# Attention steps with score and value units in twos, maxima of two heads in one instruction, and their rows moved by ScalarE and a DMA

## The chip, the cores and the metric

The kernel runs on the 8 cores of one Trainium2 chip. Each core works on one of eight batch elements and talks to no other. The time is the device time of the slowest core in microseconds (us). A core has five engines that run their own queues in order and meet at semaphores: TensorE (PE), VectorE (DVE), ScalarE (ACT), GpSimd (POOL) and SyncE (SP), which here only issues DMAs. TensorE writes to PSUM, eight banks of 512 float32 for each of 128 partitions.

## What is computed

A transformer block with adaptive layer norm on x (8, 1024, 256), in float32:

```
mod = (silu(c) @ wmod) -> sa, ca, ga, sb, cb, gb;  ga, gb kept at least 0.25 from zero
h = layernorm(x) * (1 + ca) + sa;  h = layernorm(h) * ln_scale + ln_bias
c_q = h @ w_down_q.T;  c_kv = h @ w_down_kv.T
q, k = rope(c_q @ w_up_q.T), rope(c_kv @ w_up_k.T);  v = c_kv @ w_up_v.T       16 heads of 64
attn = softmax(q k.T / 8) v;  x = x + ga * (attn @ w_out.T + residual)
h = layernorm(x) * (1 + cb) + sb
ffn = gelu(h W1.T + scale * h m1.T + b1) W2.T + scale * (...) + b2,  m1, m2 made from tokens 1 to 16
x = x + gb * ffn
```

## The kernel before

The 16 heads are taken as 8 pairs, p = 0 to 7, one **step** each. Two heads lie side by side on the 128 partitions. The 1024 queries are two halves of 512 columns, the 1024 keys eight tiles of 128, so that a step has 16 **score units** i (half i // 8, key tile i % 8). A score unit is eight matmuls into two PSUM banks, one for each head: three products of float32 split into a high and a low part (L627, `T<-q_high,k_high` and two more), and one that subtracts each query's maximum (L629, `T<-mrows,spread`). ScalarE turns each bank into exponentials (L762, 256 in all) in a ring of eight buffers `Pt`. A **value unit** multiplies the two heads' exponentials with V and adds up in the output bank (L605, `O<-Pt,Vp`; four matmul records). GpSimd adds the exponentials up (L879, `acc`).

Between the units of step p TensorE does work for the next pair and for the one before, at places called slots (two for each score unit: slot 2i behind score unit i, slot 2i + 1 behind the value unit that follows it). The tables `STEP`, `FIRST` (step 0) and `LAST` (step 7) say what stands where:
- "max1" and "max2": **maxima units**. A product of the high parts alone (L445), into one bank for each head, which VectorE reduces to one maximum for each query (L1005, `mxp`). Units 0 to 7 belong to query half 0, 8 to 15 to half 1. Of the next pair ten are done in this step, six in its own.
- "rows1" and "rows2": when eight maxima units are reduced (L1009, `mx`), TensorE transposes them (L452) and VectorE writes them, through a diagonal mask, as rows (L1015, `mrows<-M,diag`) for L629.
- "rope": products for the next pair's q and k (L401) and VectorE's rotation of them (L988 to L992); ScalarE then makes the high part (L686) and VectorE the low one (L998, "low").
- "sum": the denominators of the pair before (L459), copied by VectorE (L1209). SyncE's `finish` brings them to 128 partitions (`cs`), VectorE inverts them (L1025, "invert"), and SyncE writes the inverse to DRAM and reads it back spread over the partitions (`rb`). "normalise": VectorE multiplies the pair's output by it (L1030).

PSUM is shared out as three banks M (maxima, rope, rows, sums), three T (scores) and two O (output, one for each half). `m_bank` and `t_bank` hand banks out in the order of the lists `m_order` and `t_order`: a unit waits until the unit three before it in its list has been read. Each engine's queue is written out in the order of these tables; no scheduler moves anything.

In step 7 TensorE also begins the output projection (L469, "out"), transposes of the second norm (L479, "turn") and the products for the low-rank part (L487, "lora"), which wait for VectorE's `h_l`, `sodd` and `D_sb` (L1109, L1070, L1073). The feed-forward part follows.

Of the kernel before, what the change touches and what calls it, by code (L numbers as in the profile page):

```python
# [18 lines left out]
S, D = 1024, 256  # L19
H, DH = 16, 64  # L20
# [18 lines left out]
M_RING = T_RING = 3  # L39
# [9 lines left out]
V_EARLY, V_LATE, V_RATE = 4, 14, 100  # L49

MAX2 = [(slot, "max2", n) for n, slot in enumerate((1, 3, 5, 7, 9, 10), EARLY)]
MAX1 = [(slot, "max1", n) for n, slot in enumerate((15, 16, 18, 20, 21, 23, 24, 26, 29, 30))]
SUM = [(slot, "sum", n) for n, slot in enumerate((8, 11))]
ROPE = [(slot, "rope", n) for n, slot in enumerate((0, 2, 4, 6))]
LOW, INVERT, NORMALISE = ([(None, what, n) for n in range(count)]
                          for what, count in (("low", 2), ("invert", 1), ("normalise", 1)))
ROWS1, ROWS2 = [(28, "rows1", 0)], [(13, "rows2", 1)]
# [4 lines left out]
OWN = [(slot, "max2", n) for n, slot in enumerate((0, 1, 3, 5, 7, 9, 11, 12), MAXIMA // 2)]  # L64
FIRST = OWN[:2] + [(2, "rope", 0)] + OWN[2:3] + [(4, "rope", 1)] + OWN[3:4] + [(6, "rope", 2)] + OWN[4:5] + \
        [(8, "rope", 3)] + OWN[5:] + [(14, "rows2", 1)] + \
        [(slot, "v", n) for n, slot in enumerate((8, 11), V_LATE)]


LAST = [(n * 4 // 3, "max2", n + EARLY) for n in range(MAXIMA - EARLY)] + [(9, "rows2", 1), (11, "sum", 0), (11, "sum", 1)] + \  # L70
       [(19, "own_sum", 0), (22, "out", 0), (None, "norm", 0), (22, "out", 1), (24, "turn", 0), (None, "spread", 0),
        (30, "lora", 0), (31, "lora", 1)]
# [8 lines left out]
HIGH_AT = (7, 11)  # L81
# [3 lines left out]
ROOT_AT = (12,)  # L85
# [4 lines left out]
def step_items(p):  # L90

    if p == 0:
        return FIRST + [item for item in STEP if item[1] in ("low", "max1", "rows1")]
    return LAST if p == NP - 1 else STEP

# [16 lines left out]
def m_order():  # L112
    units = [("mod", 0, 0), ("mod", 0, 1), ("mod", 0, 2)]
    for half, first in ((0, range(1)), (1, range(1, 3))):
        units += [("c", kind, half) for kind in (1, 0)] + [(what, 0, n) for n in first for what in ("proj", "swap")]
    units += [("max", 0, n, h) for n in range(MAXIMA // 2) for h in range(2)] + [("rows", 0, 0)]
    for p in range(NP):
        for slot, what, n in step_items(p):
# [4 lines left out]
            elif slot is not None and what not in ("turn", "v"):  # L123
                units.append(m_unit(p, what, n))
# [1189 lines left out]
```

## Time and profile before

| | |
|---|---|
| runs | 550.83 us median of 3 (550.25 to 564.56) |
| the profiled execution | 552.18 us |
| its span on the slowest core, 6 | 550.3 us (cores: 539.2 to 550.3), 7568 instructions |
| busy, share of span | PE 93%, DVE 74%, POOL 58%, ACT 41%, weight loads 53% |
| first score product of the steps | 70.2, 119.3, 168.6, 218.0, 269.0, 319.9, 369.2, 418.6 us |

The span is what the profiler recorded between the first and the last instruction; 1.9 us of the execution lie around it. A matmul's record is longer than the interval to the next one, since matmuls overlap, so intervals between starts are what the sums need.

### The profile page before, as it was taken

What the parts mean: (1) busy time and instruction counts of PE and PEld (TensorE: products, weight loads), DVE (VectorE), ACT (ScalarE), POOL (GpSimd) and SP (SyncE); (2) the same over time, 40 slices, a digit from 0 to 9 for tenths busy, and PEclk for the clock granted to TensorE, in tenths of its full rate; (3) what the DMA queues carried; (4) which work ended last, traced back from release to release, by engine and by line L of the source; (5) the groups of instructions that cost most, each with busy time, mean ns of one, the idle gap of its engine ahead of it and who ended that gap; (6) DMA issues with size and microseconds to landing.
All of it is one profiled execution on the core that took longest, in us unless ns stands there. A gap on an engine that the chain in (4) does not pass through costs nothing.

```text
span 550.3 us, 7568 instructions; the slowest of 8 cores (539.2 to 550.3 us)
## 1 busy us (share of the span) xinstructions
PE 513.4 (93%) x2792; PEld 291.9 (53%) x2792; DVE 406.9 (74%) x645; ACT 223.1 (41%) x424; POOL 318.0 (58%) x157
## 2 busy tenths in 40 slices
PE   4897999999989998999999899989998989799997
PEld 4674454444435444544454354445444457288997
DVE  2777976868887787978687777879787784798742
ACT  1252544443443444345335434443443331253560
POOL 2355435975895698578568946985776861700000
PEclk8598999999999999999899999999999999799999
DMA  7400200010020011001000200100010500000001
GB/s 197 171 2 0 97 0 1 0 40 1 1 50 38 1 41 35 14 1 50 38 1 2 48 39 2 40 28 11 2 39 9 222 1 1 1 1 0 20 20 39
DMA packets 11347, 17.95 MB, mean 33 GB/s; under 512 B 4784, under 2 KB 8240, under 8 KB 10800
## 3 DMA queue, kind: packets, MB, share of 16 engines
q1 hardware_dynamic: 10624, 15.90, 9.2%
q10 hardware_dynamic: 688, 1.57, 1.0%
q8 instruction: 23, 0.38, 0.3%
q14 instruction: 12, 0.10, 0.1%
HBM read 12.13 MB, written 1.10 MB: 24 GB/s over the span
## 4 chain that ended last, share of the span: by engine, by line
PE 73%; DVE 18%; DMA 4%; issue 2%; ACT 1%; ACTq 0%; SPq 0%; DVEq 0%
PE O L605 18%; PE T L627 12%; PE M L401 9%; PE M L445 8%; PE M L469 5%; DVE mxp L1005 5%; PE T L494 4%; PE M L494 4%; PE T L629 4%; DVE VS L1030 4%; DMA VS<-in_w_mod 3%; DVE k_low L998 2%; PE M L459 2%; DVE mrows L1015 2%; PE T L428 2%
## 5 line engine op out<-in xcount | busy, mean ns | idle before, releaser
L879 POOL TENSOR_TENSOR acc<-acc,Pt 128x1024 f32<-128x1024 f32 x96 | 237.5, 2474 | 75.5 <-ACT Pt L762 69.0
L762 ACT ACTIVATE Pt<-T 128x512 f32<-128x512 f32 x256 | 139.6, 595 | 232.6 <-PE T L629 232.6
L1005 DVE TENSOR_REDUCE mxp<-M 128x1 f32<-128x512 f32 x256 | 161.9, 682 | 31.6 <-PE M L445 30.3
L605 PE MATMUL O<-Pt,Vp 128*64 128x512 f32 x512 | 139.1, 626 | 0.0
L445 PE MATMUL M<-k_high,q_high 64*128 64x512 f32 x256 | 66.7, 467 | 3.8 <-DVE mxp L1005 3.8
L445 PEld LDWEIGHTS M<-k_high,q_high 64*128 64x128 f32 x256 | 30.6, 186 | 65.3 <-issue 23.6
L879 POOL TENSOR_TENSOR acc<-Pt 128x1024 f32<-128x1024 f32 x16 | 38.1, 2381 | 44.6 <-ACT Pt L762 44.6
L627 PE MATMUL T<-q_high,k_high 64*128 64x512 f32 x256 | 59.6, 449 | 0.5 <-DVE mrows L1015 0.5
L627 PE MATMUL T<-q_low,k_high 64*128 64x512 f32 x256 | 52.4, 395 | 0.0
L627 PE MATMUL T<-q_high,k_low 64*128 64x512 f32 x256 | 52.3, 394 | 0.0
L629 PE MATMUL T<-mrows,spread 64*128 64x512 f32 x256 | 51.8, 390 | 0.0
L605 PEld LDWEIGHTS O<-Pt,Vp 128*64 128x64 f32 x512 | 26.0, 135 | 47.0 <-issue 35.6
L627 PEld LDWEIGHTS T<-q_high,k_high 64*128 64x128 f32 x256 | 24.6, 187 | 46.3 <-ACT Pt L762 25.2
L810 POOL TENSOR_TENSOR rstd<-ve,neg_half 128x4 f32<-128x4 f32 (+1 forms) x8 | 7.8, 972 | 61.8 <-DVE ve L911 61.8
L988 DVE TENSOR_TENSOR swapped<-M,cos_sin 128x512 f32<-128x512 f32 x28 | 19.3, 689 | 25.7 <-PE M L401 25.7
L1015 DVE TENSOR_TENSOR mrows<-M,diag 8x512 fp32r<-8x512 f32 x32 | 21.8, 680 | 16.9 <-PE M L452 16.7
L469 PE MATMUL M<-wo,VS 128*128 128x256 f32 x128 | 28.2, 380 | 1.8 <-DVE VS L1049 1.8
L629 PEld LDWEIGHTS T<-mrows,spread 64*128 64x128 f32 x256 | 25.7, 186 | 5.4
L627 PEld LDWEIGHTS T<-q_high,k_low 64*128 64x128 f32 x256 | 25.7, 186 | 5.3
L469 PEld LDWEIGHTS M<-wo,VS 128*128 128x128 f32 x128 | 24.2, 190 | 5.9 <-issue 2.7
L627 PEld LDWEIGHTS T<-q_low,k_high 64*128 64x128 f32 x256 | 25.8, 188 | 2.6
L1030 DVE TENSOR_TENSOR VS<-VS,rb 128x1024 f32<-128x1024 f32 x6 | 19.8, 3303 | 0.4 <-DMA rb<-inverse_sums 0.4
(167 smaller groups left out, 749.2 us busy)
## 6 DMA issues: line engine op xcount, KB each, us to landing
Vp<-VS SPq DMA_DIRECT2D x8, 512.0 KB, 2.9
rb<-inverse_sums SPq DMA_DIRECT2D x12, 256.0 KB, 3.9
w_sb<-in_w SPq DMA_DIRECT2D x2, 1024.0 KB, 10.5
xt<-in_x SPq DMA_DIRECT2D x2, 512.0 KB, 9.7
VS<-in_w_mod ACTq DMA_DIRECT2D x1, 1024.0 KB, 17.4
wp<-in_w_pair SPq DMA_DIRECT2D x8, 128.0 KB, 4.0
cos_sin<-in_rope SPq DMA_DIRECT2D x1, 1024.0 KB, 14.4
wo<-in_w_out SPq DMA_DIRECT2D x1, 1024.0 KB, 6.7
```

The source lines that it names most:

```text
L401: mm = pe.matmul(bank[:, :], weights(w, kind), (c_h, c_l)[m][:, kind, cols], start=(i == 0), stop=(i == len(PASSES) - 1))
L445: pe.matmul(bank[:, :], q_high[p % 2][head(h), t * P:(t + 1) * P], k_high[p % 2][head(h), half * HALF:(half + 1) * HALF], start=True, stop ...
L469: mm = pe.matmul(bank[:, t * D:(t + 1) * D], VS[:, f, (TPQ * q + t) * P:(TPQ * q + t + 1) * P], wo[:, f, :], start=(f == 0), stop=(f == NP ...
L494: mm = pe.matmul(bank[:, cols], of(weights[w], k), of(moving[m], k), start=(k == 0 and i == 0), stop=(k == n - 1 and i == len(PASSES) - 1))
L605: mm = pe.matmul(OB[half][DH * h:DH * h + DH, :], Vp[u][:, k, DH * h:DH * h + DH], Pt[:, (2 * i + h) % P_RING, :], start=(k == 0), stop=(k ...
L627: pe.matmul(banks[h][:, :], keys[head(h), kk], queries[head(h), q], start=(n == 0), stop=False)
L629: pe.matmul(banks[h][:, :], spread[head(h), :], mrows[head(h), q], start=False, stop=True)\
L762: act.activation(Pt[:, j % P_RING, :], bank[:, :], ACT.Exp, scale=SCALE).then_inc(t_used, 1)
L879: pool.tensor_tensor(sl, Pt[:, before:before + 2, :] if k == 1 else sl, Pt[:, j % P_RING:j % P_RING + 2, :], ALU.add).then_inc(add_done, 1)
L1005: dve.tensor_reduce(mxp[:, part, at, m % 2:m % 2 + 1], filled("max", p, n, h)[:, :], AX.X, ALU.max)\
L1015: wrote = dve.tensor_tensor(mrows[DH * h:DH * h + NT, part * HALF:(part + 1) * HALF] .rearrange("t (a n) -> t a n", n=P), bank[0:NT, 0:P]. ...
L1030: dve.tensor_tensor(VS[:, p, :], VS[:, p, :], rb[:, :], ALU.mult).then_inc(norm_done, 1)
```

## The change

Score units go in pairs. Four slots belong to a pair (a "batch"): slot 0 behind its first score unit, slots 1 and 2 behind its second, slot 3 behind the two value units that follow, which are those of the batch before. The last two value units of a step move behind the first score pair of the next step. One function `scores` takes the place of the loop's body, and the tables are written anew. PSUM becomes four banks M, three T and one O. Both banks of a maxima unit lie side by side and are reduced by one instruction. The transposed maxima go to a T bank; ScalarE copies them to `top` with the sign turned, and two DMAs on its own queue lay them out in one row for each head. The sums of pairs 0 to 5 also go to T banks and are copied by ScalarE.

```diff
-M_RING = T_RING = 3
+M_RING, T_RING = 4, 3
...
-STEP = ROPE[:1] + MAX2[:1] + ROPE[1:2] + MAX2[1:2] + ROPE[2:3] + MAX2[2:3] + ROPE[3:] + MAX2[3:4] + SUM[:1] + \
-       MAX2[4:] + SUM[1:] + ROWS2 + LOW[:1] + MAX1[:2] + LOW[1:] + MAX1[2:3] + INVERT + MAX1[3:6] + \
-       MAX1[6:7] + NORMALISE + MAX1[7:8] + ROWS1 + MAX1[8:]
...
+MAX1 = [(slot, "max1", n) for n, slot in enumerate((15, 16, 16, 20, 20, 23, 24, 24, 28, 28))]
...
+ROWS1, ROWS2 = [(30, "rows1", 0)], [(10, "rows2", 1)]
+STEP = MAX2[:2] + ROPE[:1] + SUM[:1] + MAX2[2:4] + ROPE[1:2] + SUM[1:] + MAX2[4:] + ROPE[2:3] + ROWS2 + ROPE[3:] + \
+       LOW[:1] + MAX1[:1] + LOW[1:] + INVERT + MAX1[1:3] + NORMALISE + MAX1[3:] + ROWS1
...
+LAST = [(slot, "max2", n) for n, slot in enumerate((0, 0, 3, 4, 4, 8), EARLY)] + \
+       [(10, "rows2", 1), (10, "sum", 0), (14, "sum", 1), (22, "own_sum", 0), (26, "out", 0), (None, "norm", 0),
+        (26, "out", 1), (30, "turn", 0), (None, "spread", 0), (31, "lora", 0), (31, "lora", 1)]
...
-        MB = [ctx.enter_context(nc.psum_tensor(f"M{i}", [P, HALF], f32)) for i in range(M_RING)]
+        M = ctx.enter_context(nc.psum_tensor("M", [P, M_RING, HALF], f32))
+        MB = [M[:, i, :] for i in range(M_RING)]
...
-        OB = [ctx.enter_context(nc.psum_tensor(f"O{i}", [P, HALF], f32)) for i in range(2)]
+        OB = ctx.enter_context(nc.psum_tensor("O", [P, HALF], f32))
...
+                    if k == 0:
+
+                        pe.wait_ge(rows_in, 32 * (2 * p + half + 1))
...
+                for batch in range(NT):
+                    for slot in range(4):
+                        if slot < 2:
+                            scores(2 * batch + slot)
+                        elif slot == 3 and (p or batch):
+
+                            for i in range(2 * batch - 2, 2 * batch):
+                                values(*((p, i) if batch else (p - 1, i + 2 * NT)))
                         for at, what, n in units:
-                            if at == 2 * i + slot:
+                            if at == 4 * batch + slot:
                                 work(what, n)
...
+            def take_rows(p, half):
+
+                bank = filled("rows", p, half)
+                if p == 0 and half == 0:
+                    act.wait_ge(const_set, 3)
+                if p:
+                    act.wait_ge(rows_in, 32 * (2 * p + half - 1))
+                act.activation(top[:, half, :], bank[0:NT, 0:P], ACT.Copy, scale=-1.0).then_inc(t_used, 1)
+                act.wait_ge(t_used, T_AT["rows", p, half] + 1)
+                for h in range(2):
+                    act.dma_start(mrows[DH * h:DH * h + 1, half * HALF:(half + 1) * HALF].bitcast(f32),
+                                  top[TPH * h:TPH * (h + 1), half, :].bitcast(f32)).then_inc(rows_in, 16)
...
-                for h in range(2):
-                    at = h * TPH + m // 2
-                    dve.tensor_reduce(mxp[:, part, at, m % 2:m % 2 + 1], filled("max", p, n, h)[:, :], AX.X, ALU.max)\
-                        .then_inc(m_used, 1)
+                filled("max", p, n, 1)
+                first = M_AT["max", p, n, 0] % M_RING
+                dve.tensor_reduce(mxp[:, part, m // 2:NT:TPH, m % 2], M[:, first:first + 2, :], AX.X, ALU.max)\
+                    .then_inc(m_used, 2)
```

The order on VectorE in the second half of a middle step. `k_low` and `q_low` are the low parts of the next pair, `rc` the reciprocal, `VS<-VS,rb` the normalisation, `mx` the end of the half's maxima. Before:

```order
L998 TENSOR_TENSOR k_low<-rot,k_high 128x1024
L1005 TENSOR_REDUCE mxp<-M 128x1 x4
L998 TENSOR_TENSOR q_low<-rot,q_high 128x1024
L1005 TENSOR_REDUCE mxp<-M 128x1 x2
L1025 RECIPROCAL rc<-cs 128x16
L1005 TENSOR_REDUCE mxp<-M 128x1 x8
L1030 TENSOR_TENSOR VS<-VS,rb 128x1024
L1005 TENSOR_REDUCE mxp<-M 128x1 x2
L1009 TENSOR_REDUCE mx<-mxp 128x8
L1015 TENSOR_TENSOR mrows<-M,diag 8x512 x2
```

And in the changed kernel:

```order
L1048 TENSOR_TENSOR k_low<-rot,k_high 128x1024
L1055 TENSOR_REDUCE mxp<-M 128x2
L1048 TENSOR_TENSOR q_low<-rot,q_high 128x1024
L1063 RECIPROCAL rc<-cs 128x16
L1055 TENSOR_REDUCE mxp<-M 128x2 x2
L1068 TENSOR_TENSOR VS<-VS,rb 128x1024
L1055 TENSOR_REDUCE mxp<-M 128x2 x5
L1059 TENSOR_REDUCE mx<-mxp 128x8
L1055 TENSOR_REDUCE mxp<-M 128x2 x4
```

The normalisation stood behind seven of the ten maxima units of the next pair (two instructions each) and stands behind three (one each); the rows are gone.

TensorE at the same place, from the value pair of batch 3 to the score unit behind the value pair of batch 4 (L657 are values, L460 maxima, L622 and L627 scores):

```order
L657 MATMUL O<-Pt,Vp 64x512 x4
L460 MATMUL M<-k_high,q_high 128x512 x2
L622 MATMUL T<-q_high,k_high 128x512 x2
L622 MATMUL T<-q_low,k_high 128x512 x2
L622 MATMUL T<-q_high,k_low 128x512 x2
L627 MATMUL T<-mrows,spread 128x512 x2
L460 MATMUL M<-k_high,q_high 128x512 x4
L622 MATMUL T<-q_high,k_high 128x512 x2
L622 MATMUL T<-q_low,k_high 128x512 x2
L622 MATMUL T<-q_high,k_low 128x512 x2
L627 MATMUL T<-mrows,spread 128x512 x2
L657 MATMUL O<-Pt,Vp 64x512 x4
```

Before, a value unit stood between any two score units; now two maxima units, one or none stand there.

ScalarE at the turn of a step in the changed kernel (before, these places held exponentials and the output's copy alone; L808 are exponentials, L742 and L745 the rows, L752 the sums, L733 the output):

```order
L808 ACTIVATE Pt<-T 128x512 x5
L742 ACTIVATE top<-T 8x128
L745 DMA mrows<-top 1x4x128 x2
L808 ACTIVATE Pt<-T 128x512 x4
L752 ACTIVATE sums<-T 128x512
L733 ACTIVATE VS<-O 128x512
L808 ACTIVATE Pt<-T 128x512 x4
L752 ACTIVATE sums<-T 128x512
```

The rows stand behind the step's last exponential, and their DMAs on ScalarE's queue ahead of the next step's first.

## Rows read from the trace of the kernel before

**Rows 1.** The page's part 1, busy us (share of the span) xinstructions:

```profile
PE 513.4 (93%) x2792; PEld 291.9 (53%) x2792; DVE 406.9 (74%) x645; ACT 223.1 (41%) x424; POOL 318.0 (58%) x157
```

**Rows 2.** Windows, two steps: length, then PE, PEld, DVE, ACT, POOL, clock, DMA:

```profile
169.80:219.20 49.40, 47.47 (x261) 22.99 (x259) 39.16 (x56) 21.08 (x40) 36.23 (x17) 1.00 0.09 25
219.20:270.10 50.90, 48.95 (x261) 23.31 (x259) 39.23 (x56) 21.07 (x40) 36.17 (x17) 0.97 0.08 24
```

**Rows 3.** Waits from 119.3 to 418.6 us: us in total, times, longest:

```profile
PE M L452 <- DVE mx L1009: 9.4, 6, 1.6
...
PE M L445 <- DVE mxp L1005: 2.3, 6, 0.4
```

**Rows 4.** Timeline of TensorE in step 7: start, us, line, operation:

```profile
438.02 1.08 PE L605 MATMUL O<-Pt,Vp 128*64 128x512 f32 x4
439.03 0.51 PE L627 MATMUL T<-q_high,k_high 64*128 64x512 f32 x2
...
439.83 0.39 PE L629 MATMUL T<-mrows,spread 64*128 64x512 f32 x2
440.15 1.08 PE L605 MATMUL O<-Pt,Vp 128*64 128x512 f32 x4
```

**Rows 5.** Timeline of ScalarE at the same place:

```profile
440.26 1.08 ACT L762 ACTIVATE Pt<-T 128x512 f32<-128x512 f32 x2 [1.05 <-PE T L629]
```

**Rows 6.** Timeline of TensorE at the end of a middle step:

```profile
215.43 0.40 PE L629 MATMUL T<-mrows,spread 64*128 64x512 f32 x2
215.68 0.49 PE L445 MATMUL M<-k_high,q_high 64*128 64x512 f32 x2
216.10 1.99 PE L605 MATMUL O<-Pt,Vp 128*64 128x512 f32 x8
218.02 0.50 PE L627 MATMUL T<-q_high,k_high 64*128 64x512 f32 x2
```

**Rows 7.** The exponentials by their line: ns min/median/max, first and last start:

```profile
L762 ACT ACTIVATE Pt<-T x256: 577/597/635, 71.4 to 473.0; 128x512 f32<-128x512 f32 x128
```

**Rows 8.** The page's part 5, the rows of maxima: busy, mean ns, idle before:

```profile
L1015 DVE TENSOR_TENSOR mrows<-M,diag 8x512 fp32r<-8x512 f32 x32 | 21.8, 680 | 16.9 <-PE M L452 16.7
```

**Rows 9.** Timeline of VectorE in the second half of a middle step:

```profile
247.80 1.31 DVE L998 TENSOR_TENSOR q_low<-rot,q_high 128x1024 fp32r<-128x1024 f32 x1
...
250.24 0.24 DVE L1025 RECIPROCAL rc<-cs 128x16 f32<-128x16 f32 x1
...
257.62 3.38 DVE L1030 TENSOR_TENSOR VS<-VS,rb 128x1024 f32<-128x1024 f32 x1
```

**Rows 10.** Timeline of SyncE's queue in the same step: two issues of rb:

```profile
252.38 1.12 SPq L318 DMA_DIRECT2D rb<-inverse_sums  x2
```

**Rows 11.** The page's part 6: KB each, median us from issue to landing:

```profile
cs<-sums SPq DMA_DIRECT2D x12, 4.0 KB, 2.0
inverse_sums<-rc SPq DMA_DIRECT2D x12, 4.0 KB, 1.5
```

**Rows 12.** The tile rb, its DMAs:

```profile
DMA to landing us min/median/max: 3.5/3.9/4.4
```

**Rows 13.** The chain that ended last, from 296 to 316 us: start, us:

```profile
301.25 0.17 DVE rc L1025
...
309.01 2.92 DVE VS L1030
```

**Rows 14.** Timeline of TensorE in step 7:

```profile
418.62 0.50 PE L627 MATMUL T<-q_high,k_high 64*128 64x512 f32 x2
...
449.32 14.05 PE L469 MATMUL M<-wo,VS 128*128 128x256 f32 x64 [1.84 <-DVE VS L1049]
...
465.43 0.66 PE L479 MATMUL T<-ident,n2buf 128*128 128x128 f32 x4
...
476.46 2.04 PE L487 MATMUL M<-D_sb,ones 128*128 128x512 f32 x2 [3.97 <-DVE D_sb L1073]
```

**Rows 15.** Windows, the stretch with that wait (columns as in rows 2):

```profile
474.00:482.00 8.00, 5.54 (x10) 1.45 (x12) 5.59 (x7) 0.00 (x0) 4.37 (x2) 0.57 0.00 0
```

More of the change, by code:

```diff
@@ L64 @@
[L64 to L72, printed above, removed]
+ROWS1, ROWS2 = [(30, "rows1", 0)], [(10, "rows2", 1)]
@@ L94, in step_items, with own_place, taken_by_act @@
     return LAST if p == NP - 1 else STEP
+def own_place(p, slot):
+    return slot // 2 if slot % 4 == 0 else slot // 4 * 2 + 1
+def taken_by_act(what, p):
+    return what in ("turn", "v", "rows1", "rows2") or what == "sum" and p < NP - 1
 def m_unit(p, what, n):
@@ L122, in m_order @@
                 units += [(product, p + 1, n) for product in ("swap", "proj")]
-            elif slot is not None and what not in ("turn", "v"):
+            elif slot is not None and not taken_by_act(what, p):
                 units.append(m_unit(p, what, n))
@@ L136, in t_order @@
             units += [("score", p, 2 * i + h) for h in range(2)]
-            units += [("v", *V_UNITS[n]) if what == "v" else ("turn", 0, n)
-                      for slot, what, n in step_items(p) if what in ("turn", "v") and slot // 2 == i]
+            units += [("v", *V_UNITS[n]) if what == "v" else ("turn", 0, n) if what == "turn" else m_unit(p, what, n)
+                      for slot, what, n in step_items(p) if taken_by_act(what, p) and own_place(p, slot) == i]
     for what, q in TAIL:
@@ L146 @@
 M_AT, T_AT = ({unit: n for n, unit in enumerate(units)} for units in (M_UNITS, T_UNITS))
+assert all(at % 2 == 0 for unit, at in M_AT.items() if unit[0] == "max" and unit[3] == 0)
 assert len(M_AT) == len(M_UNITS) and len(T_AT) == len(T_UNITS)
+for step in range(NP):
+    places = [slot for slot, _, _ in step_items(step) if slot is not None]
+    assert places == sorted(places), (step, places)
 HALVES = [range(half * TPH, (half + 1) * TPH) for half in range(NHALF)]
@@ L308, in finish @@
             def finish(p):
-                sp.wait_ge(m_used, M_AT["sum", p, 1] + 1)
+                sp.wait_ge(t_used, T_AT["sum", p, 1] + 1)
                 for h in range(2):
@@ L634, in step, with values @@
                         for at, what, n in units:
-                            if at == 2 * i + slot:
+                            if at == 4 * batch + slot:
                                 work(what, n)
-                values(2 * NT - 1)
+            def values(p, i):
+                u, half, k = p % 2, i // NT, i % NT
+                pe.wait_ge(t_used, T_AT["score", p, 2 * i + 1] + 1)
+                if k == 0 and p + half > 0:
+                    pe.wait_ge(o_used, 2 * p + half)
+                if i == 0:
+                    pe.wait_ge(v_in[u], 16 * (p // 2 + 1))
+                for h in range(2):
+                    mm = pe.matmul(OB[DH * h:DH * h + DH, :], Vp[u][:, k, DH * h:DH * h + DH],
+                                   Pt[:, (2 * i + h) % P_RING, :], start=(k == 0), stop=(k == NT - 1))
+                mm.then_inc(pv_done, 1)
@@ L639, in _ @@
             for p in range(NP):
                 step(p)
+            for i in range(2 * NT - 2, 2 * NT):
+                values(NP - 1, i)
             for what, n in TAIL:
```

127 lines of the change are left out of this document (53 added, 74 removed).

## The prediction, made before the changed kernel was run

> **What bounds the kernel now.** I read the page's busy shares first, then the granted clocks, the windows over one step, and last the waits and the timelines inside a step. The busy shares [rows 1] say that TensorE is at work for 93% of the span and the next engine, VectorE, for 74%. The windows of single steps [rows 2] say the same from closer by: an undisturbed step takes 49.4 us, TensorE is busy for 47.5 of them, VectorE for 39.2, GpSimd for 36.2, ScalarE for 21.1. The step beside it took 50.9 us, with a granted clock of 0.97. So the seven steps between the first score and the last are paced by TensorE's queue, and a change counts by what it does to the intervals between TensorE's instructions. In six of the seven steps that queue stands still only twice for long [rows 3]: once for the maxima of a half (mx), 9.4 us over six steps, and once for a maximum that VectorE has not read yet, 2.3 us. That is 2.0 us a step; with 0.1 that I estimate for the slower start behind each pause, 2.2. The profiled execution took 552.2 us with a span of 550.3; the median of the runs shown is 550.8, so sums from the profile are taken as changes against 551.
>
> **Part 1: score and value units in twos.** In the plain alternation of one score unit and one value unit [rows 4] a round takes 2.13 us (438.02 to 440.15): 1.01 for the values, 0.80 from the first score product to the last, 0.32 to the next values. Two rounds are 4.26. Two value units in a row take 1.92 [rows 6]. Without waits the paired order would be 0.80 + 0.23 + 0.80 + 0.32 + 1.92 = 4.07, a gain of 0.2 a pair. But the score banks stay three, and a score unit takes two: the second head of the second unit needs the bank that the first head of the first unit leaves. ScalarE starts to read 0.43 us after the last product is issued [rows 4, 5] and one exponential takes 0.60 [rows 7]. With 0.05 for the semaphore TensorE may go on 1.08 us after that product, where it now has 1.01 us of values in between that hide this. The pair is then 0.80 + 1.08 + 0.80 + 0.32 + 1.92 = 4.92. Maxima units put into the gap are free up to 0.85 us; today one costs 0.35 (0.25 to it and 0.42 behind it, where the way without it is 0.32) [rows 6]. A step has 16 maxima units, of which 12 lie in the gap and 4 outside. Now: 8 x 4.26 + 16 x 0.35 = 39.7. Then: 8 x 4.92 + 4 x 0.35 = 40.8. That is 1.1 lost. Rope and sum units already stood beside value units before, so some switches that the 4.26 counts as removed were not paid there; I put the loss at 1.5 (0.8 to 2.2).
>
> **Part 2: maxima of both heads in one instruction, rows and sums off VectorE.** VectorE loses four row instructions of 0.68 a step [rows 8], two copies of about as much and a start for each of 16 merged maxima: some 5 us a step. It doesn't pace the step, so this pays only where TensorE waits for it: the 2.2 us of the two stalls above go.
>
> **Part 3: the rows of maxima by ScalarE and a DMA.** Now TensorE's transposes are followed by two value units and VectorE's rows. In the changed order the last unit of a step is the transpose of half 0 of the next pair, then two value units (1.92), then the first score unit, whose last product waits for the DMA. ScalarE finishes the step's last two exponentials 1.6 us after their product, copies the rows (not in the trace; the nearest rows are exponentials of 0.60 for 512 columns, so 0.2 to 0.6, I take 0.25), and issues two DMAs at 0.56 each, as SyncE's pair of 1.12 [rows 10]; a DMA as small, cs, takes 2.0 from issue to landing [rows 11]. 1.6 + 0.3 + 0.56 + 2.0 = 4.5 us after that product. TensorE arrives at its own last product after 0.3 + 0.2 + 1.92 + 0.8 = 3.2. So 1.3 us of a new wait each step (0.5 to 2.2). The other half has two pairs of units between and is hidden. The copies of the sums on ScalarE (2 x 0.6) and the four DMA issues (2.2) fit into its idle half; on SyncE the sums' own DMAs start earlier than today.
>
> **Part 4: what the new order does to the normalisation.** VectorE takes its queue in order. Today four maxima units, eight instructions, stand between the reciprocal and the normalisation; in the new order two stand there, and five behind it. The normalisation waits for rb, which SyncE fetches over DRAM after the reciprocal. The reciprocal ended at 250.48 [rows 9]; the second rb transfer was issued at about 252.94 [rows 10] and such a one takes 3.9 [rows 12], so rb was there at about 256.9, 6.4 after. Another step shows 7.6 (301.42 to 309.01) [rows 13]. I take 6.8. The normalisation itself takes 3.4 [rows 9], with GpSimd at work.
> Behind it TensorE is held by the ring: four banks are two maxima units. Count from T, the issue of the first maxima unit of the next pair (slot 15), to the unit at slot 23, which needs the bank of the unit behind the normalisation. By VectorE: 0.5 to its start, 1.2 (two heads), 1.3 q_low [rows 9], 0.25 reciprocal, 6.8, 3.4, 1.2 for one maximum, 0.1: T + 14.7 (14.2 to 15.7). By TensorE: slot 15 to 23 holds four score units and two value pairs, 2 x 4.92 + 0.3 = 10.1. It stands still for 4.6 us, and once more 0.5 when it needs the second maximum behind it: 5.2 in all (4.1 to 6.1). Today this very wait shows up as the 1.6 us before the transposes; VectorE's 5 us less work don't help, since it idles before the normalisation.
> The page DMA: Bandwidth & Descriptors of the Trainium skill (section Anatomy of one DMA) gives a DMA about 2.0 us fixed plus its bytes over 436 GB/s. By that the two hops, 4 KB and 256 KB, would be an estimated 4.6 us and not 6.8, and the hold 3.0; the trace's own landings speak against it here.
> An idle stretch of 4.0 us before the products of L487 [rows 14] was followed by a clock at 0.57 of full over 8 us [rows 15]: half speed, 1.2 GHz, for most of it. A hold of 4.6 should do the same. In the half-speed row the loss is at most 0.43 x 8 = 3.4 us, less what falls into the idle time; the smallest drop, in [rows 2], cost 1.5. I take 1.5 a step (0 to 3).
>
> **Part 5: the ends.** Before the first score the rows of pair 0 cost a DMA in place of VectorE's 1.4; products of v hide it: +0.2. Step 0 has no normalisation, but the wait for banks: -0.4. In the last step out moves from slot 22 to 26, behind 13 score units and not 11, and each pair has an empty gap; I count 36.9 us to the first out product, against 30.7 (418.62 to 449.32) [rows 14], the first taken from the cadence above: 5 pairs of units with two sum units, maxima, the row wait and one half pair. Between out and turn stand now two value and two score units, not one each (+2.8). From turn to L487 VectorE's chain of h_l, sodd and D_sb takes 11.0 [rows 14], and only one value pair covers it. End: +9 (5 to 12).
>
> **The sum.** A step: +1.5 - 2.2 + 1.3 + 5.2 + 1.5 = +7.3 on 49.4, so 56.7. The steps with a normalisation are six: 340.2 us, against 299.3 in the trace (four of 49.4 and two of 50.9): +41. With +0.2 - 0.4 + 9: +50. I forecast **601 us**, between 586 and 615 if the hold is there.
>
> **The rivals.**
> A, the forecast: the normalisation holds the maxima ring. For it speaks that today VectorE reaches the normalisation only about 0.7 us after rb lands, with four units of maxima in between, and two of them are now taken away. Chance 0.70.
> B, the hold isn't there: the reciprocal is reached earlier, or rb lands within the time that TensorE takes from slot 15 to 23. It decides at 4.6 us: so much earlier rb must be there. Six steps of 49.4 + 1.5 - 2.2 + 1.3 = 50.0 make +1, the ends +7 to +9: 559 (552 to 566). Against it: the reciprocal stands behind the first maximum of slot 15 in VectorE's queue. 0.15.
> C, the two hops are short, as by the page named in part 4: the shortest landings, 1.5 [rows 11] and 3.5 [rows 12], make 5.0; the hold is 3.4 and the drop of the clock rarer: 6 x 55 = 330, +31 and +9: 588 (578 to 592). This lies inside the range of A and counts as slower. 0.07.
> D, faster: answers between engines are quicker than the rows say, so that neither the score banks nor the ring hold TensorE. Place: the second unit of each pair, and slot 23. It decides at 0.46 us from the last product to the free bank, where the rows give 1.08. The pair is then 4.07, a step 49.4 - 2.2 - 8 x 0.85 + 1.5 + 1.3 = 43.2, and the time 551 - 40 + 6 = 517 (505 to 538). Against it: 0.43 and 0.60 are among the steadiest durations of the trace. 0.08.
>
> **How the numbers follow.** The range must hold 0.8: A and C from 578 up to 614, and B from 558 on, give about that; 558 to 614. Two per cent is about what a measurement of this kernel can tell from no change; 562 us is the bound. Slower by more: A, C and a third of B, 0.81. Within 2%: the rest of B, 0.10. Faster: D with a tail of B, 0.09.
>
> **What the changed profile would show.** An undisturbed step between two first scores of about 57 us. VectorE's normalisation with some 4 us of idle time before it, ended by the DMA of rb. TensorE waiting some 4.6 us for VectorE's maxima at the fifth or sixth unit of the next pair, with the granted clock down right behind it. Score products waiting about 0.4 to 0.85 us for ScalarE in every pair; the product of mrows at a step's start waiting some 1.3 us for a DMA; no wait for mx before the transposes. If rb turns out to be there before VectorE asks, A is wrong; if steps are under 49 us, the waits for the score banks are too.

## The result and the profile after

The changed kernel takes 590.33 us (median of 4 runs, 587.95 to 605.3), the kernel before 550.54 beside it (4 runs): a ratio of 1.071 (95% interval 1.067 to 1.074), slower. The profiled execution took 587.95 us with a span of 586.3 on its slowest core, 3. Some executions, one of these four too, were disturbed and pull a median up; ratios and steps are those of undisturbed ones.

The page's part 1 after, as [rows 1]:

```profile
PE 507.1 (86%) x2792; PEld 300.3 (51%) x2792; DVE 353.3 (60%) x473; ACT 234.1 (40%) x452; POOL 308.5 (53%) x157
```

VectorE lost 54 us of work, and TensorE's share of the span fell from 93% to 86%, with about the same work: it waits. The waits of TensorE over the whole span (us in total, times, longest), as [rows 3]:

```profile
PE M L460 <- DVE mxp L1055: 30.5, 17, 4.8
PE T L622 <- ACT Pt L808: 23.2, 47, 0.8
PE M L503 <- DVE D_sb L1111: 4.7, 1, 4.7
PE T L627 <- DMA mrows<-top: 4.7, 7, 1.2
```

The wait of the transposes for mx is gone. The waits for the score banks and for the rows' DMA are new, and the one for a maximum, at most 0.4 us in a middle step before, is up to 4.8 long. Where the longest sits, VectorE's timeline in one step says (as [rows 9]), followed by SyncE's:

```profile
257.07 1.23 DVE L1055 TENSOR_REDUCE mxp<-M 128x2 f32<-128x1024 f32 x1 [4.38 <-PE M L460]
258.21 1.64 DVE L1048 TENSOR_TENSOR q_low<-rot,q_high 128x1024 fp32r<-128x1024 f32 x1
259.78 0.24 DVE L1063 RECIPROCAL rc<-cs 128x16 f32<-128x16 f32 x1
259.94 2.28 DVE L1055 TENSOR_REDUCE mxp<-M 128x2 f32<-128x1024 f32 x2
266.87 3.08 DVE L1068 TENSOR_TENSOR VS<-VS,rb 128x1024 f32<-128x1024 f32 x1 [4.64 <-DMA rb<-inverse_sums]
269.87 3.48 DVE L1055 TENSOR_REDUCE mxp<-M 128x2 f32<-128x1024 f32 x3
```

```profile
260.05 0.80 SPq L330 DMA_DIRECT2D inverse_sums<-rc  x2
261.95 1.10 SPq L333 DMA_DIRECT2D rb<-inverse_sums  x2
```

From the end of the reciprocal (260.02) to the normalisation's start are 6.85 us, of which VectorE is idle for 4.64. TensorE at the same time:

```profile
264.73 1.94 PE L657 MATMUL O<-Pt,Vp 128*64 128x512 f32 x8
271.14 0.50 PE L460 MATMUL M<-k_high,q_high 64*128 64x512 f32 x2 [4.47 <-DVE mxp L1055]
271.48 0.40 PE L622 MATMUL T<-q_high,k_high 64*128 64x512 f32 x2
271.71 0.57 PE L622 MATMUL T<-q_low,k_high 64*128 64x512 f32 x2
272.08 0.63 PE L622 MATMUL T<-q_high,k_low 64*128 64x512 f32 x2
```

This is the maxima unit of slot 23. It starts 0.1 us after VectorE has read the first maximum behind the normalisation (269.87 + 1.2). Right behind the pause the intervals between products become longer. The windows show it: about one step (this core's own first scores are at 227.25 and 282.65), and the eight microseconds behind this pause (columns as in [rows 2]):

```profile
228.10:283.40 55.30, 47.18 (x260) 24.21 (x258) 33.01 (x34) 22.73 (x44) 34.92 (x17) 0.97 0.08 23
...
271.00:279.00 8.00, 7.86 (x42) 4.47 (x42) 4.88 (x6) 3.30 (x9) 3.67 (x2) 0.79 0.01 2
```

A granted clock of 0.79 over 8 us is 3.4 us at half speed, 1.2 GHz, and the rest at 2.4. First score products of the steps on this core: 67.1, 114.8, 170.7, 227.3, 282.7, 338.3, 394.7, 450.0 us; the six steps with a normalisation take 335.3 us, against 299.3. In four of them the clock is at half for some 3.4 us (0.97 over the step), in the two of 56.4 and 56.5 us for some 6.8 (0.94).

The step shown is only one of two kinds. The page's row of the normalisation (busy, mean ns, idle before) has a shorter instruction and a longer wait on average:

```profile
L1068 DVE TENSOR_TENSOR VS<-VS,rb 128x1024 f32<-128x1024 f32 x6 | 13.0, 2169 | 33.8 <-DMA rb<-inverse_sums 33.8
```

In the last three steps of core 3 SyncE could issue rb only 3.8 to 4.5 us after the reciprocal and not 1.9, rb was there after 8.4 to 9.1 us, and the normalisation took 1.2 to 1.6 us; TensorE's pauses are the same 4.5, once 4.8. What stays the same is the normalisation's end. In 41 of the 48 such steps of the eight cores it lies 9.9 to 10.0 us after the reciprocal's, wherever between 6.6 and 8.8 us it began. In the step shown one of GpSimd's additions runs from 266.53 to 268.87, the normalisation begins 0.34 us behind its start, and it ends 1.1 us behind its end; two more steps of this core end 1.1 behind an addition in the same way. So rb makes VectorE late, and in most steps GpSimd's addition decides by how much.

One step of another core, 6, is a natural dose. The normalisation began there in a gap of 0.14 us between two additions (the earlier ended at 207.15, the next began at 207.29). It took 1.23 us, and the addition behind it 3.31 and not 2.4:

```profile
207.16 1.23 DVE L1068 TENSOR_TENSOR VS<-VS,rb 128x1024 f32<-128x1024 f32 x1 [4.19 <-DMA rb<-inverse_sums]
```

```profile
209.57 0.50 PE L460 MATMUL M<-k_high,q_high 64*128 64x512 f32 x2 [2.16 <-DVE mxp L1055]
```

VectorE waited 0.45 us less for rb here and the normalisation is 1.85 shorter; the pause is 2.3 shorter, the clock stays up, and the step takes 52.2 us:

```profile
168.00:220.20 52.20, 45.74 (x260) 23.14 (x258) 31.06 (x34) 22.70 (x44) 36.06 (x16) 1.00 0.08 24
220.20:275.50 55.30, 47.14 (x260) 24.16 (x258) 33.26 (x34) 22.71 (x44) 35.34 (x16) 0.97 0.08 23
```

Of the 48 steps five are of this kind, with pauses of 2.2 to 2.3 us; the clock fell behind none of these, and behind each of the other 43 pauses, of 4.5 to 4.8.

The pair's other half, ScalarE's answer, and the rows' DMA, at the turn of a step on core 3:

```profile
282.65 0.50 PE L622 MATMUL T<-q_high,k_high 64*128 64x512 f32 x2
...
284.20 0.50 PE L627 MATMUL T<-mrows,spread 64*128 64x512 f32 x2 [0.59 <-DMA mrows<-top]
284.54 0.62 PE L460 MATMUL M<-k_high,q_high 64*128 64x512 f32 x4
285.48 0.50 PE L622 MATMUL T<-q_high,k_high 64*128 64x512 f32 x2 [0.31 <-ACT Pt L808]
```

```profile
281.62 0.25 ACT L742 ACTIVATE top<-T 8x128 fp32r<-8x128 f32 x1
281.90 1.20 ACTq L745 DMA_DIRECT2D mrows<-top  x2
```

### The profile page after: what moved, and what is told of

Same layout as the page of the kernel before. It is cut to its first block, busy times and chain, and to the rows that moved or that the text cites. A ratio compares the mean times of both kernels' runs of the same rounds, so it can differ in the third digit from the quotient of the medians.

```text
span 586.3 us, 7600 instructions; the slowest of 8 cores (578.5 to 586.3 us)
## 1 busy us (share of the span) xinstructions
PE 507.1 (86%) x2792; PEld 300.3 (51%) x2792; DVE 353.3 (60%) x473; ACT 234.1 (40%) x452; POOL 308.5 (53%) x157
## 4 chain that ended last, share of the span: by engine, by line
PE 67%; DMA 11%; ACT 6%; DVE 6%; issue 6%; ACTq 1%; SPq 1%; DVEq 0%
PE T L622 15%; PE O L657 14%; PE M L416 8%; ACT Pt L808 5%; PE T L627 5%; PE M L485 5%; DMA rb<-inverse_sums 4%; PE M L460 4%; PE T L510 4%; PE M L510 4%; DVE mxp L1055 4%; DMA inverse_sums<-rc 3%; DMA VS<-in_w_mod 2%; PE T L475 2%; DMA mrows<-top 2%
## 5 line engine op out<-in xcount | busy, mean ns | idle before, releaser
L929 POOL TENSOR_TENSOR acc<-acc,Pt 128x1024 f32<-128x1024 f32 x96 | 228.0, 2375 | 125.1 <-ACT Pt L808 117.6
L808 ACT ACTIVATE Pt<-T 128x512 f32<-128x512 f32 x256 | 139.6, 595 | 224.6 <-PE T L627 224.6
L1055 DVE TENSOR_REDUCE mxp<-M 128x2 f32<-128x1024 f32 x128 | 151.1, 1218 | 117.9 <-PE M L460 116.9
L657 PE MATMUL O<-Pt,Vp 128*64 128x512 f32 x512 | 124.0, 605 | 0.0
L622 PE MATMUL T<-q_high,k_high 64*128 64x512 f32 x256 | 62.5, 477 | 24.7 <-ACT Pt L808 23.2
L460 PE MATMUL M<-k_high,q_high 64*128 64x512 f32 x256 | 55.4, 462 | 30.5 <-DVE mxp L1055 30.5
L622 PEld LDWEIGHTS T<-q_high,k_high 64*128 64x128 f32 x256 | 26.8, 191 | 75.2 <-ACT Pt L808 54.8
L657 PEld LDWEIGHTS O<-Pt,Vp 128*64 128x64 f32 x512 | 32.7, 138 | 63.2 <-issue 58.4
L460 PEld LDWEIGHTS M<-k_high,q_high 64*128 64x128 f32 x256 | 26.3, 200 | 66.6 <-DVE mxp L1055 41.4
L627 PE MATMUL T<-mrows,spread 64*128 64x512 f32 x256 | 55.1, 410 | 4.7 <-DMA mrows<-top 4.7
L622 PE MATMUL T<-q_low,k_high 64*128 64x512 f32 x256 | 54.9, 409 | 0.0
L622 PE MATMUL T<-q_high,k_low 64*128 64x512 f32 x256 | 54.8, 407 | 0.0
L627 PEld LDWEIGHTS T<-mrows,spread 64*128 64x128 f32 x256 | 27.5, 194 | 11.5 <-DMA mrows<-top 7.8
L1068 DVE TENSOR_TENSOR VS<-VS,rb 128x1024 f32<-128x1024 f32 x6 | 13.0, 2169 | 33.8 <-DMA rb<-inverse_sums 33.8
L622 PEld LDWEIGHTS T<-q_high,k_low 64*128 64x128 f32 x256 | 27.4, 195 | 4.2
L622 PEld LDWEIGHTS T<-q_low,k_high 64*128 64x128 f32 x256 | 27.2, 195 | 1.5
L1042 DVE TENSOR_TENSOR rot<-M,swapped 128x512 f32<-128x512 f32 x28 | 19.4, 692 | 1.0
```

The source lines that it names most:

```text
L460: pe.matmul(bank[:, :], q_high[p % 2][head(h), t * P:(t + 1) * P], k_high[p % 2][head(h), half * HALF:(half + 1) * HALF], start=True, stop ...
L622: pe.matmul(banks[h][:, :], keys[head(h), kk], queries[head(h), q], start=(n == 0), stop=False)
L627: pe.matmul(banks[h][:, :], spread[head(h), :], mrows[head(h), q], start=False, stop=True)\
L657: mm = pe.matmul(OB[DH * h:DH * h + DH, :], Vp[u][:, k, DH * h:DH * h + DH], Pt[:, (2 * i + h) % P_RING, :], start=(k == 0), stop=(k == NT ...
L808: act.activation(Pt[:, j % P_RING, :], bank[:, :], ACT.Exp, scale=SCALE).then_inc(t_used, 1)
L929: pool.tensor_tensor(sl, Pt[:, before:before + 2, :] if k == 1 else sl, Pt[:, j % P_RING:j % P_RING + 2, :], ALU.add).then_inc(add_done, 1)
```

## The experiments

Theory: the normalisation, which waits for rb, stands in VectorE's queue ahead of maxima that the ring needs (A). Rivals: VectorE's load, and the pairs of units as the main loss.

**1. The normalisation behind seven maxima units.**

```diff
-       LOW[:1] + MAX1[:1] + LOW[1:] + INVERT + MAX1[1:3] + NORMALISE + MAX1[3:] + ROWS1
+       LOW[:1] + MAX1[:1] + LOW[1:] + INVERT + MAX1[1:7] + NORMALISE + MAX1[7:] + ROWS1
```

> The changed kernel with one thing moved: VectorE normalises behind seven maxima units of the next pair, as before the change, and no longer behind three. If the hold is the landing of rb plus the ring of four banks, no maxima product waits for longer than about 1 us in the second half of a step, the clock stays up, and a middle step goes from 55.4 us to 55.4 - 4.5 - 0.4 - 1.3 = 49.2; six of them give back 37 us: 551 (546 to 558). Rival one, VectorE's queue is simply too long there (the normalisation's 3 us hold the ring wherever it stands): the hold moves two batches on and shrinks by 1 us at most, 575 to 588. Rival two, the pairs of units are the main loss and the hold only fills time that TensorE would lose at the score banks anyway: 570 to 580.

Measured: ratio 1.009 (1.006 to 1.012) to before, median 556.3. One line moved gives back 34 of 39 us (1.071 less 1.009, times 550.5).

```profile
PE T L622 <- ACT Pt L808: 21.3, 41, 0.8
PE M L460 <- DVE mxp L1055: 8.7, 23, 0.7
```

```profile
221.20:271.20 50.00, 45.74 (x260) 23.12 (x258) 33.03 (x34) 22.70 (x44) 35.87 (x17) 1.00 0.09 25
```

There is no long wait, and the clock is at 1.00. The step is 50.0 and not 49.2: a maxima unit at slot 28 now waits 0.6 to 0.7 us behind the normalisation's 3.1, which I had left out. So hold and clock together cost 5.3 us in a step whose clock fell for 3.4 us (55.3), and 5.8 on average (55.9 in steps 2 to 6 of the changed kernel).

**2. The normalisation behind five maxima units.** The table has `MAX1[1:5] + NORMALISE + MAX1[5:]`.

> A dose of the same: the normalisation behind five of the maxima units. The unit that is held is then the second of slot 24 and no longer that of slot 23. TensorE reaches it some 2.2 us later (one maxima unit, one score unit, one maxima unit), VectorE frees its bank at the same time as before. Theory of rb's landing: hold 4.5 - 2.2 = 2.3 us a step, at a third line of the order, step 52.7, time about 571 (565 to 577), half-way between the changed kernel and the version behind seven. If the hold were a matter of VectorE's load alone, it would stay at 3.5 us or more, 580 to 588. Whether a pause of 2.3 us still takes the clock down is open; without a drop it is 566.

Measured: ratio 1.046 (1.039 to 1.053), with times of 575.5 to 579.2 us, around the upper end of my range. The pause is 2.9 us in each step and not 2.3, since TensorE gets from slot 23 to the second unit of slot 24 in 1.5 us and not in my 2.2. As a dose it still lies between the two neighbours, 4.5 and none. The page's longest wait and two neighbouring steps of core 6, one without and one with a drop of the clock behind that same pause:

```profile
PE M L460 <- DVE mxp L1055: 20.9, 17, 2.9
```

```profile
281.30:333.60 52.30, 45.73 (x262) 23.19 (x260) 31.54 (x34) 22.70 (x44) 35.73 (x16) 1.00 0.08 24
333.60:387.50 53.90, 47.30 (x262) 23.59 (x260) 31.23 (x34) 22.69 (x44) 36.30 (x17) 0.97 0.07 21
```

A half-speed stretch costs 1.6 us. Behind these equal pauses the clock fell in four of the six steps.

**3. The changed order, without the wait for rb.**

```diff
-                dve.wait_ge(rb_in, 32 * (p + 1))
...
-                dve.tensor_tensor(VS[:, p, :], VS[:, p, :], rb[:, :], ALU.mult).then_inc(norm_done, 1)
+                dve.tensor_tensor(VS[:, p, :], VS[:, p, :], cos_sin[:, 0, :], ALU.mult).then_inc(norm_done, 1)
```

This kernel leaves out the division by the sums in six pairs. The DMAs of rb are still issued; SyncE waits for them at the end of each pair's list, and VectorE once, ahead of the last steps' sums.

> The order of the changed kernel untouched, but the normalisation multiplies by a tile that is in SBUF from the start (the cosines) and doesn't wait for rb; the DMAs are all still issued, and SyncE waits for them at the end of its list. It leaves out the division by the sums in six pairs. VectorE does as much work in the same order. Theory of rb's landing: the normalisation starts about 5.6 us after the first maxima product of the next pair, ends at 8.6, the bank that was held is free at 9.8, and TensorE comes at 10.1: no hold, step 49 to 50 us, time 551 (546 to 558). Rival, VectorE's load: the hold stays above 3 us and the time above 575.

Measured: the profiled execution took 553.76 us, a step 49.7; the only other execution took 581.77. VectorE's order is unchanged, the normalisation follows at once, and no unit waits for long:

```profile
251.38 2.32 DVE L1068 TENSOR_TENSOR VS<-VS,cos_sin 128x1024 f32<-128x1024 f32 x1
```

```profile
PE M L461 <- DVE mxp L1056: 5.2, 17, 0.6
```

This tells the two apart: it is neither VectorE's load nor the order as such, but the order together with a DMA that isn't there yet. GpSimd adds here too, and the normalisation takes 2.3 us: without the wait for rb that alone holds nothing.

**4. Units alternating again, the rest as changed.**

```diff
-                        elif slot == 3 and (p or batch):
-
-                            for i in range(2 * batch - 2, 2 * batch):
-                                values(*((p, i) if batch else (p - 1, i + 2 * NT)))
                         for at, what, n in units:
-                            if at == 4 * batch + slot:
+                            if at == 4 * batch + slot and slot != 3:
+                                work(what, n)
+                        if slot in (0, 2) and (p or batch):
+                            i = 2 * batch - 2 + slot // 2
+                            values(*((p, i) if batch else (p - 1, i + 2 * NT)))
+                        for at, what, n in units:
+                            if at == 4 * batch + slot and slot == 3:
                                 work(what, n)
```

> The changed kernel with one value unit behind each score unit again (the units of each batch alternate, score, value, score, value; everything else stays, the normalisation too). TensorE's waits for the score banks (0.47 to 0.94 us in each of 8 pairs, some 5 us a step) go, and two switches between the kinds of product come back in each pair. I predicted a loss of 1.5 us a step for the pairs; it comes back less 0.5, since TensorE then reaches the held maxima unit earlier and waits longer for it; the one output bank is read by ScalarE some 0.3 us too late twice a step. Step 54.5 to 55, time 583 (577 to 588). Rival, the pairs are the main loss: under 570. Rival, the pairs cost nothing or gain what they save in switches: 588 or above.

Measured: ratio 1.059 (1.054 to 1.064), steps of 55.0 us.

```profile
PE M L460 <- DVE mxp L1057: 33.9, 17, 5.1
PE T L627 <- DMA mrows<-top: 9.4, 7, 1.4
```

The waits for the score banks are gone, and TensorE comes earlier to both other waits: the hold is 5.1, the rows' wait 1.4. The pairs are not the main loss.

**5. Edits 1 and 4 together.**

> Both edits that were tried alone: the normalisation behind seven maxima units, and one value unit behind each score unit in each batch. In the run with the alternation alone a step of 55.0 holds a wait of 5.17 for the maximum behind the normalisation, about 1.7 of half clock behind it, 1.52 for the rows' DMA and 0.42 for a second maximum; without them 46.2. In the run with the late normalisation alone a step of 50.0 holds 3.3 for the score banks, 1.6 for maxima and 0.7 for the rows; without them 44.4. If these waits are separate, both edits give a step of 46.2 + 1.5 + 0.8 = 48.5, and the time is 556 - 9 = 547 (543 to 552). Rival: the waits for the score banks only cover another wait of the same size (rows and maxima), then the step stays at 50 and the time at 556.

Measured: ratio 0.991 (0.988 to 0.995), median 546.4, steps of 48.9. The gains add up as expected, so the waits were separate.

**6. Edit 1 and the rows' transpose at slot 26.** `ROWS1 = [(26, "rows1", 0)]`, `MAX1[7:8] + ROWS1 + MAX1[8:]`.

> The late normalisation, and the transpose of the next pair's rows moved from slot 30 to slot 26, one batch earlier. ScalarE's copy and its two DMAs then have a batch more before the next step's first score unit. The wait of the product of mrows for the DMA, 0.74 us in each of six steps and 1.5 once, goes: 5 to 6 us less, 551 (548 to 555). Rival: ScalarE's DMA issues in the middle of the exponentials (0.6 us each) delay the release of score banks by as much as was gained: 556.

Measured: ratio 1.060 (1.057 to 1.064), steps of 54.7. Neither my expectation nor the rival foresaw it. The rows' wait is gone, and another stands in its place:

```profile
PE T L467 <- DVE mx L1059: 26.9, 8, 4.2
```

```profile
321.50 2.38 DVE L1055 TENSOR_REDUCE mxp<-M 128x2 f32<-128x1024 f32 x2 [1.68 <-PE M L460]
323.80 3.13 DVE L1068 TENSOR_TENSOR VS<-VS,rb 128x1024 f32<-128x1024 f32 x1
326.86 1.22 DVE L1055 TENSOR_REDUCE mxp<-M 128x2 f32<-128x1024 f32 x1
328.11 0.17 DVE L1059 TENSOR_REDUCE mx<-mxp 128x8 f32<-128x16 f32 x1
```

Here rb is there (no idle time before the normalisation), and the 3.13 us of the instruction itself stand ahead of the maximum that the transpose waits for. It is a hold in a second place, now without a wait for rb: 3.1 of the 4.2 us are the normalisation itself, and 1.1 is a wait that run 9 has too. The mean clock of that core is 0.96 again.

**7. Edits 1, 4 and 6 together.**

> Late normalisation, alternating units and early rows together. From the step of 48.5 that I expect for the first two, the rows' wait of 1.5 goes: 47.0, and the time is 547 - 10 = 537 (533 to 545), faster than the kernel before the change. Rival: with alternation the early rows collide with ScalarE's exponentials, which come evenly spaced there, and it ends where the first two edits end, 547.

Measured: ratio 0.987 (0.985 to 0.989), with times of 543.1 to 544.5 us, at the upper end of my range, and steps of 48.3 and not 47.0. The transpose still waits 1.1 us for mx, by the cause of run 6; with alternating units the normalisation took 1.2 and not 3.1.

**8. The same with two reductions for each maxima unit.**

```diff
-                filled("max", p, n, 1)
-                first = M_AT["max", p, n, 0] % M_RING
-                dve.tensor_reduce(mxp[:, part, m // 2:NT:TPH, m % 2], M[:, first:first + 2, :], AX.X, ALU.max)\
-                    .then_inc(m_used, 2)
+                for h in range(2):
+                    at = h * TPH + m // 2
+                    dve.tensor_reduce(mxp[:, part, at, m % 2:m % 2 + 1], filled("max", p, n, h)[:, :], AX.X, ALU.max)\
+                        .then_inc(m_used, 1)
```

> The same three edits, but each maxima unit is reduced by two instructions on VectorE, one for each head, as before the change. That is some 16 starts more in each step, about 2.5 us of VectorE. Theory: TensorE paces the step and VectorE has idle time, so the step changes by what the second half of a unit comes later at the places that wait for maxima, 0.2 us at two or three places: the time is within 4 us of the version with one instruction. Rival: VectorE's time counts in full, 15 us or more slower.

Measured: ratio 0.984 (0.980 to 0.987), the same as run 7, steps of 48.35. The page's rows of VectorE's maxima in runs 7 and 8:

```profile
L1057 DVE TENSOR_REDUCE mxp<-M 128x2 f32<-128x1024 f32 x128 | 151.9, 1220 | 97.1 <-PE M L460 95.9
```

```profile
L1057 DVE TENSOR_REDUCE mxp<-M 128x1 f32<-128x512 f32 x256 | 159.3, 682 | 89.6 <-PE M L460 89.2
```

The merged instruction saves 7.4 us of a VectorE that isn't the bound, and no time.

**9. The normalisation behind mx, rows at slot 26, in pairs.** `INVERT + MAX1[1:8] + NORMALISE + ROWS1 + MAX1[8:]`.

> The run with early rows showed the hold in a new place: the transpose waited 4.2 us for mx, since the last maximum of the half stands behind the normalisation on VectorE, and the normalisation behind rb. Here the normalisation goes behind all eight maxima units of half 0 and mx, with the rows at slot 26 and the pairs of units as in the changed kernel. If the normalisation's place ahead of work that TensorE asks for is the whole cost, nothing waits for mx, the rows' DMA is hidden, and the step is 50.0 - 0.7 = 49.3, the time 551 (548 to 555). Rival: moving the rows is itself what costs (ScalarE's copy and issues in the middle of its exponentials), then 580 or above stays.

Measured: ratio 1.010 (1.007 to 1.014), steps of 50.0 and not 49.3; the times, 556.5 to 558.3 us, lie above my range. The hold of 4.2 is gone, so the place of the normalisation was its cause; but the transpose waits 1.1 us in six steps (7.4 with a seventh wait) even so, since mx needs two reductions after the products of slot 24 and the transpose stands one score unit behind them. That takes what the hidden DMA gave.

**10. The same, alternating.**

> The same with one value unit behind each score unit. The version with all three edits had a step of 48.3, in which the transpose waited 1.2 for mx behind the normalisation, and one maximum 0.4. Without the former the step is 47.1, seven steps give 8 us: 544 - 8 = 536 (533 to 540). Rival: the normalisation, now 2 us later, holds the two last maxima units or the first ones of the next step, and the time stays at 542 or above.

Measured: ratio 0.977 (0.974 to 0.981), median 540.0, steps of 48.1 and not 47.1. The wait for mx went, a score product waits instead for ScalarE's copy of the rows:

```profile
PE T L622 <- ACT top L744: 5.2, 6, 0.9
```

**11. The same, with own_sum, out and turn one batch earlier in the last step** (slots 18, 22 and 26; one of GpSimd's inverse roots, `ROOT_AT`, moves along).

> The same, and in the last step own_sum, out and turn one batch earlier (slots 18, 22, 26), about where they stood before the change. Between turn and the low-rank products stand then two score units and three value units and not one value unit, 4.3 us more cover for VectorE's chain of h_l, sodd and D_sb. In the changed kernel that chain took 7.2 us from turn, before the change 11.0 with GpSimd's additions beside it: sodd 2.35 and not 0.22, D_sb 4.49 and not 2.35. If the additions are what makes them slow, the chain grows back to about 11, the wait for D_sb stays at 4 to 5.5 us, and out waits 1 to 2 for VS: the time is within 2 us of the version without this edit. Rival, the chain was short for another reason: sodd and D_sb stay at 0.22 and 2.35, the wait falls to about 1, and the time by 3 us.

Measured: ratio 0.986 (0.983 to 0.990), about 0.9% slower than run 10; I had expected the two within 2 us. VectorE behind turn, and GpSimd beside it:

```profile
461.57 1.47 DVE L1149 TENSOR_TENSOR h_l<-h3T,h_h 128x512 fp32r<-128x512 f32 x1 [5.86 <-ACT h_h L720]
462.97 2.33 DVE L1110 TENSOR_SCALAR sodd<-h3T,ls_bc 128x16 f32<-128x16 f32 x1
465.21 4.49 DVE L1113 TENSOR_TENSOR D_sb<-ident,h3T 128x1024 f32<-128x1024 f32 x2
```

```profile
457.59 11.03 POOL L931 TENSOR_TENSOR acc<-acc,Pt 128x1024 f32<-128x1024 f32 x4 [6.32 <-ACT Pt L810]
```

The mechanism held: from turn to the low-rank products are 11.4 us again, against 7.1 in run 10, where sodd took 0.22 and the two of D_sb 2.35. These 4.3 us and out's wait of 1.8 outweigh what the earlier places give: the last step and all behind it take 3.4 us more than in run 10.

**12. Run 10 with the rows at slot 28.** `ROWS1 = [(28, "rows1", 0)]`.

> The fastest version so far with the transpose of the rows one score unit later, at slot 28 and not 26. There the step was 48.1 and not the 47.1 that I expected, since in each step a score product waited 0.9 us for the bank that the rows leave: ScalarE's copy of the rows stood behind the last of a group of exponentials and the four copies of the neighbouring weights (1.3 us), which lie between the two exponentials of that unit. At slot 28 those copies are over. If that collision is the whole of it, the wait goes, the DMA has still two score units and some values to land (about 4 us), and the step is 47.2: six steps of 0.9 us, 540 - 5 = 535 (532 to 538). Rival: the rows then land too late and the product of mrows waits as long at the start of the next step, 540.

Measured: ratio 0.976 (0.972 to 0.979), faster than the kernel before. The interval overlaps that of run 10, so of the two the ratio names no faster one, but the step does: the wait for ScalarE's copy is gone, and no other wait has come in its place.

```profile
258.40:305.80 47.40, 46.89 (x262) 21.84 (x260) 32.95 (x34) 22.91 (x45) 35.45 (x17) 1.00 0.09 26
```

A step is 47.3, TensorE busy for 46.9 of it. So nearly everything of the change but the pairs can stay, once the rows stand one score unit earlier: it was mainly the place of one VectorE instruction that made it slow.

## Why the prediction was right, and where not

I forecast 601 us, slower, by case A; 590 was measured, inside A's 586 to 615.

**The hold, +5.2: the mechanism right, the size 0.5 too large.** Runs 1 and 3 take the hold away by two different edits. TensorE waited 4.5 us at slot 23 (I said 4.6). The second stand-still of 0.5 that I put behind it did not come: behind the pause TensorE's products run at half speed and it waits for no further maximum. Of the 4.5 the parts fit less well than the sum. Rb was there 6.4 to 9.1 us after the reciprocal (I took 6.8) and the normalisation took 1.2 to 3.4 (I took 3.4), yet together they came to 9.9 to 10.0 in 41 of 48 steps (I had 10.2), since GpSimd's addition sets the end. I had the right total because my 3.4 was read with GpSimd at work; what held it there I didn't ask. Had rb alone decided, I estimate a pause of 2.6 in the step shown: the 2.2 of core 6 and 0.46 more, as rb came after 6.85 us and not 6.39. That the addition is the cause is read from where the ends lie; no run moves it.

The landings (rb alone 3.9 us in the page's part 6) speak against the two hops of 4.6 that I had worked out from the page DMA: Bandwidth & Descriptors of the Trainium skill (section Anatomy of one DMA, whose fit is for DMAs that GpSimd issues; here SyncE issues them). Case C, whose 588 lies nearer to the measured time than my 601, does so by luck: its 5.0 for the two hops was not seen in any of the 48 steps.

**The clock, +1.5, a little small.** A half-speed stretch of 3.4 us costs 1.6 (run 2), and in two of the six steps of core 3 it was twice as long and the step 1.0 longer, which makes 1.9 on average. Hold and clock together came to 5.8 on average and not 6.7: 0.5 of that is the second stand-still and 0.6 the wait at slot 28 that run 1 keeps, while the clock took 0.4 more; 0.2 stay open.

**The pairs, +1.5, right.** The waits for the score banks are 0.3 to 0.8, as worked out from 0.43 and 0.60. The steps without a hold are 1.1 us longer in pairs (50.0 against 48.9, runs 1 and 5), and 1.9 (50.0 against 48.1, runs 9 and 10), with different small waits in each.

**The rows' DMA, +1.3, too large.** TensorE waited 0.6 us (0.74 over the usual interval) in most steps, 1.2 in one; the copy took 0.25 as assumed. The DMA was shorter than the 2.0 of cs: the product started 1.7 after the second issue. At the start of step 1 this wait is the longest, 1.2 to 1.5, and on some cores the clock falls behind it: step 1 takes 58.8 us on core 1 and 56.0 on core 3, and 52.4 against 50.0 in run 1. That I didn't see; in run 9, with the rows earlier, step 1 takes 50.0 like the others.

**VectorE's load, no gain by itself, right** (run 8). The old stalls, -2.2, went.

**A step without the hold**, 50.0 by case B's sum, is the 50.0 of run 1, in part by luck: errors of the rows (-0.6), pairs and small waits cancel. The six steps: +36.0 measured, +41 forecast.

**The end, +9, is the step that failed.** It came to +4.6, below its range of 5 to 12. The out products come 36.8 us after the first score (I said 36.9), and turn 19.0 after that (+2.9, I said 2.8). But from turn to the low-rank products I kept VectorE's 11.0 us; it took 7.25, which is 3.8 of the 4.4 us by which the term was wrong, and 0.6 lie behind these products:

```profile
505.78 0.66 PE L495 MATMUL T<-ident,n2buf 128*128 128x128 f32 x4
506.36 1.94 PE L657 MATMUL O<-Pt,Vp 128*64 128x512 f32 x8
513.03 3.75 PE L503 MATMUL M<-D_sb,ones 128*128 128x512 f32 x4 [4.73 <-DVE D_sb L1111]
```

```profile
508.85 1.62 DVE L1147 TENSOR_TENSOR h_l<-h3T,h_h 128x512 fp32r<-128x512 f32 x1 [6.52 <-ACT h_h L718]
510.40 0.22 DVE L1108 TENSOR_SCALAR sodd<-h3T,ls_bc 128x16 f32<-128x16 f32 x1
510.53 2.35 DVE L1111 TENSOR_TENSOR D_sb<-ident,h3T 128x1024 f32<-128x1024 f32 x2
```

Turn now comes behind the last score unit, and GpSimd's additions end at 509.9, ahead of sodd and D_sb; before, they ran beside them (sodd 2.35, the two of D_sb 4.49 us). I took VectorE's durations over and didn't ask who runs beside them. Run 11 puts turn back and gets 2.33 and 4.49. It looks like the same effect as on the normalisation.

**Step 0 and the start.** Step 0 took 47.6 (-1.4, forecast -0.4). The start was 3.1 us shorter on the profiled core. A wait for the first weights' DMA took 3.3 us there, 7.2 before, and 5.6 to 8.5 on the profiled cores of the other runs, so I don't count it as an effect of the change. With +36.0, -1.4, +4.6 and -3.1 the spans differ, but for rounding, by the 36.0 that the profiles show. The medians differ by 39.8, since the profiled execution before lies 1.6 above its median and the one after 2.4 below.

## What to carry to other kernels

In an in-order queue, look at each instruction that waits for a slow transfer and count what stands behind it and who needs that, in a ring how many units ahead the producer can run; its best place is behind the last thing that another engine needs soon. Work taken off an engine that isn't the bound (54 us here) need not buy anything, and one instruction moved on it cost 34. Before a duration is carried over to a new place, look at which engine ran beside it. And when a wait seems explained by one releaser, look at several steps: here rb came up to 2.2 us later and the pause stayed the same.

## What the runs showed of the hardware

The same VectorE multiplication of 128x1024 took 1.23 us where it began between two of GpSimd's additions, the next of which then took 3.3 us and not 2.4, and 3.1 where it began 0.34 us after an addition had; it then ended 1.1 us behind the addition's end. D_sb took 2.35 and 4.49 us, and sodd, 16 columns, 0.22 and 2.33, without additions beside them and with. After each of the 43 pauses of 4.5 to 4.8 us of TensorE on the eight cores its clock fell to half, for some 3.4 or 6.8 us on core 3; after pauses of 2.9 (run 2) it fell in four steps of six, after 1.5 at the start of step 1 on some cores of run 1, and after none of the five of 2.2 to 2.3. A small DMA from ScalarE's queue was awaited for 1.7 us from the second of its two issues; two hops over DRAM, 4 and 256 KB, took 6.4 to 9.1 us from the reciprocal's end to the first use, and where they took 8 and more, SyncE issued the second hop 3.5 to 4.5 us after the reciprocal and not 1.9.
